# A hybrid attention, scan and expert kernel on eight cores: the identity loaded by itself, tile 0 normalized first, and more idle matmuls

## The chip, the cores and the metric

The kernel runs on all eight cores of one Trainium2 chip. Each core works on one of the eight sequences of the batch (512 tokens of 128 channels) with the same program and the same weights, and no core waits for another. The metric is the device time in microseconds of the slowest core. The TensorE clock has two levels, 1.2 and 2.4 GHz; the profile gives the clock that was granted, as a share of full.

## What is computed

```python
x = x + attn(layernorm(x))    # 16 heads of 8, rotary, keys j with 0 <= i - j <= 64
x = x + moe(layernorm(x))     # 8 experts, top 2: y = ((u * sigmoid(u)) * v) @ W3[e], u = x @ W1[e], v = x @ W2[e]
x = x + scan(layernorm(x))    # h = exp(d*A)*h + (d*x)*B;  y = h.C + D*x, over 512 tokens
x = x + moe(layernorm(x))     # the same experts
```

`qkv = x @ w_attn.T` is split in q, k and v; `scan` is a selective state space with 16 states for each of the 128 channels.

## The kernel before

The 512 tokens are four tiles of 128. Attention goes tile by tile. For tile n the steps are: `stat` (mean and variance on VectorE, the reciprocal root on GpSimd), `xn` (VectorE writes the normalized tile to `a_xn`, TensorE transposes it with the identity to `psT`, ScalarE copies it to `a_xnT`), `qkv` (TensorE, matmuls at L818 to L820), `rope` and `stack` (VectorE, GpSimd; q and k rotated and split in a high and a low half), `va` (ScalarE copies v out of PSUM), `tr` (TensorE transposes the stacks, ScalarE copies them), `m`/`red` (scores for the row maxima: TensorE puts the mask in with the matmul at L841, VectorE reduces), `q2`, `p`/`e` (scores again, exponentials on ScalarE), `v`, `yc`, `y`, `yt`, `out`. `wh` and `wl` split the weights of the experts in a high and a low half, on ScalarE and on VectorE or GpSimd. Experts are the steps `up`, `split`, `down`; the scan is in two halves of 256 tokens, with `decay`, `drive`, `state`, `gather` for eight pairs of channel groups each.

The order of all steps is written out by hand in one list, `SCHEDULE`. Every engine walks through this list and takes the steps that concern it, in that order; between engines there are semaphores only. So the place of a step in the list is its place in each engine's queue, and an engine that waits holds up all that stands behind.

A few steps matter here. `casts:0` is VectorE's alone: it makes the diagonal matrix `D_diag` (identity times D) and two one-column constants, all of use in the scan only; it waits for the load `first`. `wd:0` multiplies two small weights of the scan. The steps `fill:k` are TensorE's alone: `FILL` = 2 matmuls of a constant tile, 128x512, into a bank that nobody reads then. The same idle matmuls, eleven, open TensorE's program (L786). `xn:1` on VectorE waits until `xn:0` is transposed, since there is one `a_xn`.

The loads are issued by SyncE in this order: x tile 0, `first` (297 KB: qkv weights, identity and eight small arrays in one), x tile 1, x tiles 2 and 3, `second` (masks, 16-bit identities, projection), w1, w2, the scan's weights, w3. They all run on the core's one queue. Each load signals its own semaphore. On VectorE `stat:1` waits for x tile 1 and `stat:2` for tiles 2 and 3; the statistics of tile 0 stand ahead of the list.

```python
            pe.wait_ge(idle_made, 1)
            keep_busy(bank[0][:], 11)
            pe.wait_ge(*loaded["first"])
```

Of the kernel before, what the change touches and what calls it, by code (L numbers as in the profile page):

```python
# [66 lines left out]
SMALLS = (("cos", 4 * TILES), ("sin", 4 * TILES), ("nsin", 4 * TILES), ("iota", E), ("A", G), ("D", 1), ("dtb", 1), ("g", E))  # L67
FIRSTS = (("qkvT", 3 * C), ("ident", P), *SMALLS)
SECONDS = (("mask_q", P), ("mask_k", P), ("ident_bf", P // 2), ("ident16", P // 2), ("projT", C))
# [33 lines left out]
v:7 yt:2 up:1 split:0 split:1 wl:9 y:3 out:2 up:2 down:0 wh:9 yt:3 up:3 split:2 wh:10 down:1 up:4 wl:10 out:3 norm:3  # L103
down:2 split:3 up:5 wh:11 norm:4 norm:5 split:4 split:5 down:3 up:6 enter:1 wl:11 down:4 up:7 down:5 split:6 split:7
up:8 route:1 gates:1 up:9 down:6 split:8 up:10 down:7 norm:6 split:9 split:10 up:11 down:8 norm:7 norm:8 up:12 down:9
split:11 split:12 scan_in:0 up:13 down:10 delta_1:0 down:11 delta_2:0 up:14 parts:0 split:13 down:12 inputs_B:0 up:15
decay:0 drive:0 drive:1 split:14 state:0 down:13 decay:1 state:1 inputs_C:0 drive:2 decay:2 down:14 split:15 drive:3
decay:3 state:2 state:3 down:15 gather:0 norm:9 drive:4 drive:5 norm:10 norm:11 state:4 state:5 decay:4 decay:5
scan_in:1 gather:1 delta_1:1 drive:6 decay:6 drive:7 delta_2:1 inputs_C:1 gather:2 parts:1 fill:0 fill:1 state:6
state:7 decay:7 decay:8 inputs_B:1 drive:8 drive:9 decay:9 state:8 state:9 gather:3 scan_sum:0 decay:10 scan_out:0  # L110
decay:11 norm:12 norm:13 drive:10 drive:11 norm:14 state:10 decay:12 state:11 gather:4 decay:13 enter:2 decay:14
drive:12 drive:13 decay:15 state:12 state:13 up:16 drive:14 route:2 gather:5 up:17 drive:15 split:16 gates:2 up:18
down:16 split:17 split:18 state:14 up:19 down:17 split:19 state:15 up:20 down:18 gather:6 split:20 up:21 gather:7
scan_sum:1 down:19 split:21 scan_out:1 norm:15 norm:16 up:22 norm:17 down:20 up:23 split:22 enter:3 down:21 up:24
split:23 split:24 down:22 up:25 route:3 down:23 gates:3 up:26 down:24 split:25 up:27 down:25 split:26 split:27 up:28
down:26 up:29 split:28 down:27 up:30 down:28 split:29 split:30 up:31 down:29 split:31 down:30 down:31
"""
ORDER = tuple((step, int(k)) for step, k in (x.split(":") for x in SCHEDULE.split()))
FILL = 2

# [7 lines left out]
def layers(nc, sb, psum, sem, X, K, W, M, x_in, x_out, dram, groups, loaded):  # L128
# [185 lines left out]
    with nc.Block() as block:  # L314

        @block.vector
        def _(dve):
# [464 lines left out]
        def _(pe):  # L782
# [22 lines left out]
            def turned(n):  # L805
                pe.wait_ge(axn_ready, n + 1)
                free("xn", n)
                pe.transpose(psT[:, 0:P], axn[:], K["ident"]).then_inc(turn_up, 1)
# [267 lines left out]
        def _(sp):  # L1076
# [28 lines left out]
def build(nc, x_in, x_out, dram):  # L1105

    with ExitStack() as outer:
# [3 lines left out]
        def sem(name):  # L1111
# [11 lines left out]
        for n, s in (("w1", (P, E, HID)), ("w2", (P, E, HID)), ("w3", (P, E, HC, C))):  # L1123
# [100 lines left out]
```

## Time and profile before

| | us |
|---|---|
| median of 3 runs | 162.07 (161.38 to 162.21) |
| profiled execution, its own time | 161.57 |
| its span, slowest core (core 4) | 159.8 |
| spans of the eight cores | 155.8 to 159.8 |
| TensorE busy on core 4 | 137.2 (86%) |
| VectorE busy on core 4 | 124.7 (78%) |
| ScalarE busy on core 4 | 93.2 (58%) |
| GpSimd busy on core 4 | 81.2 (51%) |

All views are of core 4 unless they say otherwise. The span runs from the first to the last instruction of a core, and times in the trace count from its start. In the trace, PE is TensorE's matmul, PEld its weight load, DVE is VectorE, ACT ScalarE, POOL GpSimd, SPq the queue of SyncE from which loads are issued. A matmul's recorded duration has a tail in it, so a series of them is read by the starts.

### The profile page before, as it was taken

Reading aid. Unit: us, or ns where it says so; the run is one execution under the profiler, and the core shown is the slowest. Engines: PE = TensorE matmul, PEld = TensorE weight load, DVE = VectorE, ACT = ScalarE, POOL = GpSimd, SP = SyncE. Lnnn points to the kernel's source line nnn. Section 1 sums busy time; section 2 is a strip of 40 time slices with the busy share of each in tenths; the row PEclk is TensorE's granted clock in tenths of the full one; section 3 lists DMA queues with packets and bytes.
Section 4 is the critical chain, followed back from the end, with each engine's and each line's share of the span. In section 5 each row is a group of like instructions: output and inputs, shape, how many; then the busy total and the mean of one; then the engine's idle time right before and its main releaser. Section 6 shows DMA issues by size and latency. Waiting matters only on the chain.

```text
span 159.8 us, 4412 instructions; the slowest of 8 cores (155.8 to 159.8 us)
## 1 busy us (share of the span) xinstructions
PE 137.2 (86%) x1673; PEld 100.8 (63%) x1673; DVE 124.7 (78%) x334; ACT 93.2 (58%) x189; POOL 81.2 (51%) x92
## 2 busy tenths in 40 slices
PE   6567999979999999989987779397889999999972
PEld 2154665554578987879775445245467867889861
DVE  4376798899667695786789999989999968776672
ACT  3014139994599977456897436445765554545540
POOL 3453123244208979477134966068456985446350
PEclk9955699999999999999999999959999999999998
DMA  5999700000000000000000000000000000000001
GB/s 46 288 279 299 279 6 0 4 4 4 0 6 0 4 2 0 4 2 0 4 0 0 4 0 0 0 6 0 2 0 0 4 0 4 0 0 33 6 0 33
DMA packets 2116, 5.29 MB, mean 33 GB/s; under 512 B 240, under 2 KB 1328, under 8 KB 1712
## 3 DMA queue, kind: packets, MB, share of 16 engines
q1 hardware_dynamic: 1952, 4.96, 10.6%
q8 instruction: 13, 0.21, 0.6%
q10 hardware_dynamic: 144, 0.07, 0.1%
q14 instruction: 7, 0.06, 0.1%
HBM read 4.76 MB, written 0.26 MB: 31 GB/s over the span
## 4 chain that ended last, share of the span: by engine, by line
PE 54%; DVE 18%; ACT 12%; issue 7%; POOL 3%; DMA 3%; SPq 1%; DVEq 0%; ACTq 0%; POOLq 0%
PE bank L939 7%; PE bank L941 6%; PE bank L940 6%; PE bank L1019 6%; PE bank L841 5%; DVE m_hf L475 4%; ACT s_abar L764 4%; PE bank L979 3%; DMA X<-x_dram 3%; PE bank L987 3%; PE bank L981 3%; PE bank L898 2%; DVE a_mx L388 2%; PE bank L818 2%; PE bank L855 1%
## 5 line engine op out<-in xcount | busy, mean ns | idle before, releaser
L582 POOL TENSOR_TENSOR m_hl<-m_hf,m_hh 128x512 f16<-128x512 f32 x31 | 35.7, 1162 | 25.3 <-ACT m_hh L714 25.2
L475 DVE TENSOR_TENSOR m_hf<-m_su,bank 128x512 f32<-128x512 f32 x32 | 21.9, 683 | 13.5 <-ACT m_su L707 5.8
L707 ACT ACTIVATE m_su<-bank 128x512 f32<-128x512 f32 x32 | 19.1, 596 | 13.7 <-PE bank L941 13.4
L592 POOL TENSOR_TENSOR s_hc<-s_hst,s_Crep 128x512 f32<-128x512 f32 x16 | 20.2, 1271 | 13.3 <-DVE s_hst L546 7.5
L1019 PE MATMUL bank<-s_parts,k_sel 128*128 128x256 f16 x128 | 18.5, 287 | 6.6 <-ACT s_abar L764 5.5
L714 ACT CAST m_hh<-m_hf 128x512 f16<-128x512 f32 x32 | 19.6, 615 | 7.5 <-DVE m_hf L475 7.5
L493 DVE SCALAR_TENSOR_TENSOR X<-bank,m_gate,X 128x128 f32<-128x128 f32 x64 | 19.3, 344 | 2.8 <-PE bank L987 2.2
L764 ACT ACTIVATE s_abar<-bank,k_first 128x256 f32<-128x256 f32 (+1 forms) x32 | 13.4, 470 | 12.0 <-PE bank L1019 12.0
L979 PE MATMUL bank<-w_w3h,m_hh 128*128 128x128 f16 x128 | 17.7, 219 | 3.0 <-DVE X L493 2.0
L1019 PEld LDWEIGHTS bank<-s_parts,k_sel 128*128 128x128 f16 x128 | 11.7, 101 | 13.3 <-ACT s_abar L764 8.6
L939 PE MATMUL bank<-m_xh,w_w2h 128*128 128x256 f16 x64 | 17.5, 273 | 1.0 <-DVE m_hf L475 1.0
L939 PE MATMUL bank<-m_xh,w_w1h 128*128 128x256 f16 x64 | 17.5, 273 | 0.6 <-ACT m_su L707 0.4
L981 PE MATMUL bank<-w_w3l,m_hh 128*128 128x128 f16 x128 | 17.7, 219 | 0.0
L941 PE MATMUL bank<-m_xh,w_w2l 128*128 128x256 f16 x64 | 17.4, 273 | 0.0
L940 PE MATMUL bank<-m_xl,w_w2h 128*128 128x256 f16 x64 | 17.4, 273 | 0.0
L941 PE MATMUL bank<-m_xh,w_w1l 128*128 128x256 f16 x64 | 17.4, 273 | 0.0
L940 PE MATMUL bank<-m_xl,w_w1h 128*128 128x256 f16 x64 | 17.4, 272 | 0.0
L979 PEld LDWEIGHTS bank<-w_w3h,m_hh 128*128 128x128 f16 x128 | 12.4, 98 | 5.5 <-issue 3.5
L987 PE MATMUL bank<-w_w3h,m_hl 128*128 128x128 f16 x128 | 12.4, 219 | 0.9 <-POOL m_hl L582 0.9
L841 PE MATMUL bank<-k_second 128*128 128x512 bf16 x32 | 10.5, 411 | 2.5 <-DVE a_q2T L398 1.1
L981 PEld LDWEIGHTS bank<-w_w3l,m_hh 128*128 128x128 f16 x128 | 12.5, 98 | 0.2
L388 DVE TENSOR_REDUCE a_mx<-bank 128x4 f32<-128x512 f32 x16 | 10.3, 684 | 2.6 <-PE bank L855 2.5
(157 smaller groups left out, 293.6 us busy)
## 6 DMA issues: line engine op xcount, KB each, us to landing
w_w<-w_dram SPq DMA_DIRECT2D x3, 1024.0 KB, 11.7
k_sel<-sel_dram SPq DMA_DIRECT2D x1, 512.0 KB, 11.2
k_first<-first_dram SPq DMA_DIRECT2D x1, 297.0 KB, 4.9
k_second<-second_dram SPq DMA_DIRECT2D x1, 256.0 KB, 4.8
X<-x_dram SPq DMA_DIRECT2D x2, 64.0 KB, 3.4
X<-x_dram SPq DMA_DIRECT2D x1, 128.0 KB, 5.1
w_BC<-BC_dram SPq DMA_DIRECT2D x1, 128.0 KB, 11.0
out_dram<-X SPq DMA_DIRECT2D x1, 128.0 KB, 1.7
```

Source lines behind the costliest of these rows:

```text
L475: dve.tensor_tensor(hf[:, n % 2, :], su[:, n % 2, :], v, ALU.mult).then_inc(h_ready, 1)
L493: ins = dve.scalar_tensor_tensor(X[:, t0 + i, :], psY[:, i * P:(i + 1) * P], gate[:, b, i, e:e + 1], X[:, t0 + i, :], ALU.mult, ALU.add)
L582: pool.tensor_tensor(hl[:, n % 4].rearrange("p c t -> p (c t)"), hf[:, n % 2, :], hh[:, n % 4].rearrange("p c t -> p (c t)"), ALU.subtract ...
L592: pool.tensor_tensor(hc[:, k % 4], hst[:, p], Crep[:, s, :].unsqueeze(1).broadcast_to([P, 2, HT]), ALU.mult).then_inc(hc_ready, 1)
L714: act.copy(hh[:, n % 4].rearrange("p c t -> p (c t)"), hf[:, n % 2, :]).then_inc(hh_ready, 1)
L764: ins = act.activation(abar[:, p, j, first:], psE[:, j, first:], ACT.Exp, scale=W["A"][:, g:g + 1])
L939: pe.matmul(out, wh, xh[:, b, :], start=True, stop=False)
L940: pe.matmul(out, wh, xl[:, b, :], start=False, stop=False)
L941: return pe.matmul(out, wl, xh[:, b, :], start=False, stop=True)
L979: pe.matmul(out, hh[:, slot, c, tok], W["w3h"][:, e, c, :], start=(i == c == 0), stop=False, skip_group_check=True)
L981: pe.matmul(out, hh[:, slot, c, tok], W["w3l"][:, e, c, :], start=False, stop=False, skip_group_check=True)
L1019: ins = pe.matmul(bank[:, j, :], K["sel"][:, g * P:(g + 1) * P], parts[:, s, part, low, :], start=(low == 0), stop=(low == 1))
```

## The change

The identity `ident` leaves the combined load `first` (now 233 KB) and is a load of its own (64 KB), issued between x tile 0 and `first`. TensorE waits for `ident` before its first transpose and for `first` before the first `qkv`. TensorE opens with nine idle matmuls instead of eleven. There are six fill groups, of 2, 3, 3, 6, 2 and 2: the first three are in the opening, the last three are in the scan, where there were two groups of 2. The list `SCHEDULE` is written anew. Its opening puts `casts:0 xn:0` ahead of `stat:1 stat:2`; `casts:0` now waits for both loads. Later steps are exchanged at many places in attention and at a few in the rest.

```diff
-FIRSTS = (("qkvT", 3 * C), ("ident", P), *SMALLS)
+FIRSTS = (("qkvT", 3 * C), *SMALLS)

 SCHEDULE = """
-stat:1 xn:0 stat:2 qkv:0 xn:1 rope:0 qkv:1 va:0 stack:0 tr:0 va:1 xn:2 rope:1 wh:0 va:2 stack:1 m:0 qkv:2 red:0 m:1
-xn:3 rope:2 red:1 neg:0 tr:1 qkv:3 stack:2 e:0 q2:0 wh:1 m:2 red:2 p:0 rope:3 vz:0 tr:2 m:3 v:0 e:1 p:1 wh:2 wh:3 e:2
-red:3 neg:1 m:4 stack:3 q2:1 wl:0 yc:0 v:1 red:4 p:2 tr:3 y:0 p:3 m:5 e:3 yt:0 wl:1 v:2 red:5 yc:1 v:3 neg:2 m:6 wl:2
-wl:3 wl:4 q2:2 red:6 va:3 y:1 p:4 out:0 wh:4 wh:5 wh:6 wl:5 red:7 m:7 e:4 wl:6 yt:1 e:5 neg:3 p:5 out:1 norm:0 q2:3
-v:4 p:6 e:6 norm:1 norm:2 v:5 yc:2 wl:7 casts:0 wd:0 enter:0 p:7 y:2 route:0 e:7 up:0 gates:0 v:6 yc:3 wl:8 wh:7 wh:8
...
-scan_in:1 gather:1 delta_1:1 drive:6 decay:6 drive:7 delta_2:1 inputs_C:1 gather:2 parts:1 fill:0 fill:1 state:6
-state:7 decay:7 decay:8 inputs_B:1 drive:8 drive:9 decay:9 state:8 state:9 gather:3 scan_sum:0 decay:10 scan_out:0
+casts:0 xn:0 stat:1 stat:2 fill:0 qkv:0 va:0 xn:1 fill:1 rope:0 fill:2 qkv:1 xn:2 stack:0 tr:0 rope:1 xn:3 stack:1
+va:1 red:0 rope:2 va:2 wh:0 m:0 qkv:2 m:1 red:1 neg:0 tr:1 stack:2 qkv:3 e:0 q2:0 m:2 tr:2 red:2 rope:3 p:0 e:1 m:3
+vz:0 wh:1 red:3 p:1 neg:1 wh:2 va:3 v:0 e:2 wh:3 e:3 stack:3 q2:1 m:4 v:1 p:2 wl:0 tr:3 yc:0 wl:1 red:4 wl:2 wl:3 y:0
+p:3 wl:4 red:5 neg:2 m:5 yt:0 v:2 yc:1 v:3 wd:0 q2:2 m:6 red:6 p:4 out:0 wh:4 y:1 e:4 m:7 wl:5 wl:6 red:7 wh:5 yt:1
...
+drive:5 scan_in:1 norm:11 gather:1 state:4 state:5 delta_1:1 drive:6 decay:6 drive:7 delta_2:1 parts:1 fill:3 fill:4
+inputs_C:1 state:6 gather:2 decay:7 inputs_B:1 decay:8 fill:5 state:7 drive:8 drive:9 decay:9 gather:3 scan_sum:0
...
 """
-FILL = 2
+FILLS = (2, 3, 3, 6, 2, 2)

             def casts(k):
                 dve.wait_ge(*loaded["first"])
-                dve.tensor_scalar(W["D_diag"][:], K["ident"], W["D"], None, ALU.mult).then_inc(consts_made, 1)
+                dve.wait_ge(*loaded["ident"])
+                dve.tensor_scalar(W["D_diag"][:], K["ident"][:], W["D"], None, ALU.mult).then_inc(consts_made, 1)
...
-                keep_busy(bank[0][:], FILL)
+                keep_busy(bank[0][:], FILLS[k])
...
                 if n == 0:
+                    pe.wait_ge(*loaded["first"])
                     pe.wait_ge(pads_made, 2)
...
-            keep_busy(bank[0][:], 11)
-            pe.wait_ge(*loaded["first"])
+            keep_busy(bank[0][:], 9)
+            pe.wait_ge(*loaded["ident"])
...
             sp.dma_start(X[:, 0:1, :], x_in[:, 0:1, :]).then_inc(x_first, 16)
+            load("ident")
             load("first")
             sp.dma_start(X[:, 1:2, :], x_in[:, 1:2, :]).then_inc(x_second, 16)
```

## Rows read from the trace of the kernel before

**Rows 1.** Spans and mean granted clock of two of the eight cores.

```profile
core 1: 155.8 us, clock 1.000
...
core 4: 159.8 us, clock 0.955
```

**Rows 2.** Stretches of core 4, TensorE: length, busy (matmuls), granted clock, DMA share, GB/s.

```profile
8.00:9.00 1.00, 1.00 (x7) 0.89 0.84 246
9.00:18.00 9.00, 6.86 (x42) 0.50 0.97 310
18.00:19.00 1.00, 1.00 (x7) 0.50 0.72 295
...
104.00:106.00 2.00, 1.93 (x10) 0.59 0.00 0
```

**Rows 3.** Timeline of core 4, 0 to 11 us: start, duration, engine, line; [idle before <-releaser].

```profile
1.16 0.42 SPq L1079 DMA_DIRECT2D k_first<-first_dram  x1
1.64 0.42 SPq L1083 DMA_DIRECT2D X<-x_dram  x1
...
6.31 0.29 DVE L339 BATCH_NORM_STATS2 a_st<-X 128x6 f32<-128x128 f32 x1 [2.92 <-DMA X<-x_dram]
...
6.74 0.32 DVE L350 TENSOR_SCALAR a_xn<-X,a_mv,a_rstd 128x128 f32<-128x128 f32 x1
...
7.20 0.30 PE L808 MATMUL psT<-k_first,a_xn 128*128 128x128 f32 x1 [1.40 <-DVE a_xn L350]
7.90 0.67 PE L818 MATMUL bank<-k_first,a_xnT 128*128 128x256 f32 x2 [0.40 <-ACT a_xnT L652]
...
10.58 1.19 PE L818 MATMUL bank<-k_first,a_xnT 128*128 128x256 f32 x2 [1.25 <-ACT a_v L656]
```

**Rows 4.** Core 4, issue to landing: `first` (KB, us); the three loads of x.

```profile
k_first<-first_dram SPq DMA_DIRECT2D x1, 297.0 KB, 4.9
...
DMA to landing us min/median/max: 2.1/4.7/5.1
```

**Rows 5.** Timeline of core 4, TensorE, later instructions of the same kinds.

```profile
14.58 1.03 PE L841 MATMUL bank<-k_second 128*128 128x512 bf16 x2 [0.89 <-ACT a_qkT L661]
...
21.27 0.59 PE L841 MATMUL bank<-k_second 128*128 128x512 bf16 x2
...
99.50 1.04 PE L786 MATMUL bank<-a_idle 128*128 128x512 bf16 x4
```

**Rows 6.** Timeline of core 1, TensorE: the opening, and the fill of the scan.

```profile
1.21 4.88 PE L786 MATMUL bank<-a_idle 128*128 128x512 bf16 x11 [1.21 <-DVE a_idle L326]
...
9.54 0.67 PE L818 MATMUL bank<-k_first,a_xnT 128*128 128x256 f32 x2 [1.29 <-ACT a_v L656]
...
12.54 0.61 PE L841 MATMUL bank<-k_second 128*128 128x512 bf16 x2 [0.99 <-ACT a_qkT L661]
...
17.79 0.59 PE L841 MATMUL bank<-k_second 128*128 128x512 bf16 x2
...
96.00 1.04 PE L786 MATMUL bank<-a_idle 128*128 128x512 bf16 x4
96.87 0.60 PE L1019 MATMUL bank<-s_parts,k_sel 128*128 128x256 f16 x4
99.94 0.61 PE L1019 MATMUL bank<-s_parts,k_sel 128*128 128x256 f16 x4 [2.46 <-ACT s_abar L764]
```

**Rows 7.** Timeline of core 4, VectorE: the step `casts`.

```profile
43.34 0.28 DVE L379 TENSOR_SCALAR w_D_diag<-k_first 128x128 f32<-128x128 f32 x1
43.56 0.07 DVE L381 MEMSET w_shift<- 128x1 f32 x2
```

**Rows 8.** ScalarE: the second tile's copy on core 4, then `inputs_C:1` on core 1.

```profile
9.37 0.27 ACT L652 COPY a_xnT<-psT 128x128 f32<-128x128 f32 x1 [1.57 <-PE psT L808]
...
96.32 0.35 ACT L744 COPY s_Crep<-psT 128x256 f32<-128x256 f32 x1
```

More of the change, by code:

```diff
@@ L103 @@
[L103 to L107, printed above, removed]
@@ L113 @@
[L113 to L116, printed above, removed]
+casts:0 xn:0 stat:1 stat:2 fill:0 qkv:0 va:0 xn:1 fill:1 rope:0 fill:2 qkv:1 xn:2 stack:0 tr:0 rope:1 xn:3 stack:1
@@ new lines @@
+va:1 red:0 rope:2 va:2 wh:0 m:0 qkv:2 m:1 red:1 neg:0 tr:1 stack:2 qkv:3 e:0 q2:0 m:2 tr:2 red:2 rope:3 p:0 e:1 m:3
+vz:0 wh:1 red:3 p:1 neg:1 wh:2 va:3 v:0 e:2 wh:3 e:3 stack:3 q2:1 m:4 v:1 p:2 wl:0 tr:3 yc:0 wl:1 red:4 wl:2 wl:3 y:0
+p:3 wl:4 red:5 neg:2 m:5 yt:0 v:2 yc:1 v:3 wd:0 q2:2 m:6 red:6 p:4 out:0 wh:4 y:1 e:4 m:7 wl:5 wl:6 red:7 wh:5 yt:1
+wh:6 e:5 p:5 neg:3 out:1 q2:3 norm:0 norm:1 v:4 e:6 p:6 norm:2 v:5 yc:2 enter:0 e:7 p:7 y:2 route:0 up:0 yt:2 v:6 v:7
+gates:0 yc:3 wh:7 split:0 up:1 wh:8 wl:7 wl:8 split:1 out:2 y:3 up:2 wl:9 wh:9 yt:3 down:0 split:2 up:3 wh:10 down:1
@@ new lines @@
+out:3 up:4 wl:10 down:2 split:3 norm:3 up:5 down:3 norm:4 norm:5 wh:11 split:4 up:6 split:5 enter:1 down:4 up:7
+route:1 wl:11 split:6 up:8 down:5 split:7 gates:1 up:9 split:8 split:9 down:6 up:10 down:7 split:10 norm:6 up:11
+down:8 norm:7 norm:8 up:12 down:9 split:11 split:12 scan_in:0 up:13 down:10 delta_1:0 down:11 delta_2:0 up:14 parts:0
+split:13 down:12 inputs_B:0 up:15 decay:0 split:14 down:13 drive:0 drive:1 state:0 state:1 decay:1 inputs_C:0 down:14
+split:15 decay:2 drive:2 drive:3 state:2 state:3 decay:3 decay:4 down:15 norm:9 gather:0 norm:10 drive:4 decay:5
@@ new lines @@
+drive:5 scan_in:1 norm:11 gather:1 state:4 state:5 delta_1:1 drive:6 decay:6 drive:7 delta_2:1 parts:1 fill:3 fill:4
+inputs_C:1 state:6 gather:2 decay:7 inputs_B:1 decay:8 fill:5 state:7 drive:8 drive:9 decay:9 gather:3 scan_sum:0
+decay:10 state:8 state:9 scan_out:0 norm:12 norm:13 decay:11 drive:10 drive:11 decay:12 norm:14 gather:4 decay:13
+state:10 state:11 enter:2 decay:14 drive:12 drive:13 state:12 state:13 decay:15 up:16 route:2 up:17 drive:14 drive:15
+gates:2 split:16 up:18 split:17 split:18 gather:5 down:16 state:14 up:19 down:17 split:19 state:15 gather:6 up:20
@@ L117 @@
+down:18 up:21 gather:7 split:20 down:19 scan_out:1 scan_sum:1 norm:15 split:21 up:22 norm:16 norm:17 down:20 up:23
+enter:3 split:22 split:23 down:21 up:24 down:22 route:3 gates:3 up:25 split:24 split:25 down:23 up:26 down:24 up:27
+down:25 split:26 up:28 split:27 down:26 split:28 up:29 down:27 split:29 up:30 down:28 split:30 up:31 down:29 split:31
+down:30 down:31
 """
 ORDER = tuple((step, int(k)) for step, k in (x.split(":") for x in SCHEDULE.split()))
-FILL = 2
+FILLS = (2, 3, 3, 6, 2, 2)
 TURNS = [x for x in ORDER if x[0] in ("xn", "q2", "yt", "out", "enter", "route", "scan_in", "delta_1", "inputs_B",
@@ L807, in turned @@
                 free("xn", n)
-                pe.transpose(psT[:, 0:P], axn[:], K["ident"]).then_inc(turn_up, 1)
+                pe.transpose(psT[:, 0:P], axn[:], K["ident"][:]).then_inc(turn_up, 1)
             def qkv(n):
@@ L905, in turned_back @@
                 for r in range(HG):
-                    last = pe.transpose(psO[:, r * P:(r + 1) * P], yc[:, r * P:(r + 1) * P], K["ident"])
+                    last = pe.transpose(psO[:, r * P:(r + 1) * P], yc[:, r * P:(r + 1) * P], K["ident"][:])
                 last.then_inc(yo_up, 1)
@@ L911, in turned_sums @@
                 free("yt", n)
-                pe.transpose(psT[:, 0:P], yn[:], K["ident"]).then_inc(turn_up, 1)
+                pe.transpose(psT[:, 0:P], yn[:], K["ident"][:]).then_inc(turn_up, 1)
             def out(n):
@@ L926, in enter @@
                 for i in range(HTILES):
-                    ins = pe.transpose(psT[:, i * P:(i + 1) * P], xn[:, b, i, :], K["ident"])
+                    ins = pe.transpose(psT[:, i * P:(i + 1) * P], xn[:, b, i, :], K["ident"][:])
                 ins.then_inc(turn_up, 1)
@@ L994, in scan_in @@
                 for i in range(HTILES):
-                    ins = pe.transpose(psT[:, i * P:(i + 1) * P], sn[:, s, i, :], K["ident"])
+                    ins = pe.transpose(psT[:, i * P:(i + 1) * P], sn[:, s, i, :], K["ident"][:])
                 ins.then_inc(turn_up, 1)
@@ L1059, in scan_out @@
                 for i in range(HTILES):
-                    ins = pe.transpose(psT[:, i * P:(i + 1) * P], yT[:, s, i * P:(i + 1) * P], K["ident"])
+                    ins = pe.transpose(psT[:, i * P:(i + 1) * P], yT[:, s, i * P:(i + 1) * P], K["ident"][:])
                 ins.then_inc(turn_up, 1)
             pe.wait_ge(idle_made, 1)
-            keep_busy(bank[0][:], 11)
-            pe.wait_ge(*loaded["first"])
+            keep_busy(bank[0][:], 9)
+            pe.wait_ge(*loaded["ident"])
             take = {"fill": fill, "xn": turned, "qkv": qkv, "wd": scan_weights, "tr": turned_stacks, "m": maxima,
@@ L1115, in build @@
         K = {n: keep("k_" + n, list(s), dt) for n, s, dt in (
-            ("first", (P, FIRST), F32), ("second", (P, SECOND), F32), ("sel", (P, G * P), F16),
+            ("ident", (P, P), F32), ("first", (P, FIRST), F32), ("second", (P, SECOND), F32), ("sel", (P, G * P), F16),
             ("selT", (P, SUBS * QUARTER), F32),)}
@@ L1128, in build @@
         groups = {
-            "first": ("first",), "second": ("second",), "w1": ("w1",), "w2": ("w2",), "w3": ("w3",), "s": ("xd", "BC", "sel", "selT"),
+            "ident": ("ident",), "first": ("first",), "second": ("second",), "w1": ("w1",), "w2": ("w2",), "w3": ("w3",), "s": ("xd", "BC", "sel", "selT"),
         }
```

3 lines of the change are left out of this document (removed).

## The prediction

> **What bounds the kernel now.** I read the list of cores first, since the time is that of the slowest. Two of its rows are enough: core 1 keeps the full TensorE clock throughout and ends after 155.8 us; core 4 has a mean granted clock of 0.955 and ends after 159.8 us [rows 1]. They run the same program, so 4.0 us of the slowest core's span are not work that the others don't have. The stretches of core 4's TensorE say when: the granted clock falls in the slice from 8 to 9 us, stands at 0.50 of full (1.2 of 2.4 GHz) until 19 us, and is down once more near 104 us [rows 2]. Everything else in the profile is a chain that hands over between TensorE, VectorE and ScalarE, with no single engine to relieve. So I look at what TensorE did before each fall, and what each fall costs.
>
> The timeline of core 4 shows the first [rows 3]. TensorE's eleven idle matmuls end near 5.8 us; the first transpose of the normalized tile starts at 7.20, after 1.40 us of idle. It waits for `a_xn`, made by VectorE at 6.74. VectorE could not make it sooner, because `stat:1` stands ahead of `xn:0` in its order and waits until 6.31 for the second tile of x. That tile was issued at 1.64 and its landing took 4.7 us; the load `first`, with the identity in it, was issued at 1.16 and took 4.9, so it landed at 6.06 [rows 3, 4]. A second wait of TensorE, 1.25 us, comes ahead of the second `qkv` at 10.58, and this one runs at the low clock: its two 256-column matmuls take 1.19 us where the first pair took 0.67 [rows 3].
>
> What that costs is the distance to core 1 at the same instructions [rows 5, 6]. Second `qkv` (L818): 10.58 against 9.54, so 1.04 us late, nearly all from the loads. First mask matmuls (L841): 14.58 against 12.54, 2.04 late. The pair at 21.27 against 17.79: 3.48 late. Idle matmuls of the scan: 99.50 against 96.00, 3.50 late. End: 4.0 late. So on core 4 the late loads cost 1.04, the low clock early on 3.48 - 1.04 = 2.44, and the second fall 4.0 - 3.5 = 0.5 us. Those 2.94 us are what idle matmuls can win.
>
> **The change, part by part.**
>
> *The start.* The new order of VectorE begins `casts:0 xn:0 stat:1 stat:2`. Tile 0 no longer waits for tile 1. But `casts:0` waits for `first` (D lies in it) and for `ident`, and all of VectorE's queue stands behind that wait: `xn:0`, both `stat` steps, and by them GpSimd's roots and TensorE's first transpose. `first` is 64 KB smaller, but the 64 KB of `ident` go ahead of it in the same queue, and it is issued one place later, at 1.64 instead of 1.16, 0.48 us [rows 3]. Its landing is bounded by 6.06 (same bytes ahead of its end) and 6.54 (moved by the issue); nothing excludes a small gain, since the bytes per row change, but I see no row for one. I take 6.3. From there: 0.05 from landing to start (tile 1 landed at 6.34 by its 4.7 us, and VectorE started at 6.31, so nearly nothing), then the three instructions of `casts`, whose start-to-start step is 0.22 for the diagonal and 0.07 is taken for each memset [rows 7], together 0.36, then 0.46 from the start of `a_xn` to the transpose [rows 3]. 6.3 + 0.05 + 0.36 + 0.46 = 7.17, bounds 6.93 and 7.41, against 7.20 now. The start of the slowest core moves by nothing that counts, -0.03 (-0.27 to +0.21). At its old place, 43.34 on core 4, `casts` leaves the same 0.36 of VectorE free; it need not be on the path there, so this counts within the bounds for attention below.
>
> A rule speaks against a load of its own for the identity. The Trainium skill, page "DMA: Bandwidth & Descriptors", section "Rules for kernel authors", says to coalesce small transfers, since below 64 KB one pays mostly overhead; its section "Measured (HBM→SBUF, 128 partitions, SWDGE, issued from GpSimd)" has 0.95 us for 64 KB. By that page the landing would be at about 7.0 and the transpose at 7.9, an estimate 0.7 us later than the sum. The trace has only the combined load here and does not decide it.
>
> *The idle matmuls at the start.* Nine instead of eleven. The four of the scan take 1.04 us, and the next matmul starts 0.87 after the first of them: 0.22 each, and a tail of 0.17. The eleven at the start take 4.88 on core 1, (4.88 - 0.17)/11 = 0.43 each, the low clock [rows 6]. Two fewer end up to 0.86 us sooner. TensorE's wait ahead of its first transpose on core 4 grows from 1.40 to about 2 us. So I expect the clock to fall on the late cores as before. No row shows a wait of this length there with two matmuls fewer ahead of it.
>
> *The three new groups.* `fill:0` (2) stands between the transpose and `qkv:0`, where TensorE waits 0.40 us for ScalarE's copy [rows 3]. At the high clock its two take 0.44 and are as good as hidden. At the low clock they cost 0.86, so 0.46 on the path. `fill:1` and `fill:2` (3 and 3) stand ahead of `qkv:1`, in the wait of 1.25 to 1.29 us [rows 3, 6]: 1.31 at the high clock, hidden; 2.57 at the low one, 1.3 us on the path. That is the price. What it buys is a TensorE without a wait from the first transpose to the end of `qkv:1`, on core 4 some 6 us. In the trace of before the low clock lasts some ten us on core 4, with waits of 1.25 and 0.89 in it [rows 2, 3, 5]. With the wait filled I expect it to end near 12 us, as `qkv:1` begins.
>
> Core 4 then reads: transpose 7.2; `qkv:0` 7.9 to 9.2 (its end slow); transpose of tile 1 to 9.6; six idle matmuls at 0.43 to 12.2; `qkv:1` at the high clock, as on core 1 where 12.54 - 9.54 = 3.0 us lie between its start and the first mask matmuls [rows 6]: 15.2. From there core 1 needs 17.79 - 12.54 = 5.25 to the third pair: 20.45, against 21.27. Gain 0.8. If the clock is back only at 13 us, 0.4 less; if it never falls, 2.44.
>
> *Order on ScalarE and VectorE.* `va:0` now stands ahead of the copy for tile 1, so `qkv:1` waits 0.27 more (that copy [rows 8]) if the idle matmuls don't cover it; on core 4 they do. `xn:2` goes ahead of `stack:0`, 0.3 later for the first stack, and `xn:3` is off the place between `red:0` and `rope:2`, 0.3 sooner there. These cancel; 0.1 us stays, either sign. In the rest of attention `wd` moves up by some 14 us and `wl:1`, `wl:2` move on VectorE; total work is the same. 0, bounds -0.5 and +0.5.
>
> *The scan.* 6 + 2 idle matmuls instead of 2 + 2 ahead of `decay:7`, and 2 behind `decay:8`. The wait after `decay:7`, 2.46 us until ScalarE's `s_abar` [rows 6], hides the 0.87 of the four added at the high clock. `inputs_C:1` now follows `parts:1` on ScalarE: its 0.35 [rows 8] delays `decay:7`'s exponential, whose state is the second of a pair of scans on VectorE, so it is hidden; without that cover, +0.35. What is gained is the second fall, 0.5 us.
>
> Sum: -0.03 - 0.8 + 0.1 - 0.5 = -1.23 us. Profiled execution: 161.57 us, span 159.8, 1.77 around it. 159.8 - 1.23 + 1.77 = 160.34. The median of the runs, 162.07, is 0.5 above the profiled execution, so I forecast **160.8** on the scale of the median. A measurement of this kernel tells about 0.5% (0.8 us) from no change.
>
> **The rivals.**
> - *The clock never falls.* Speaks for it: core 1 has waits of 1.29 and 0.99 and keeps it [rows 6]; with the second filled there is little left. Against: the wait ahead of the first transpose is not filled but longer, and it precedes the fall. Gain 2.44 + 0.5, less 0.1: 162.07 - 2.84 = 159.2.
> - *The load of its own makes `first` late.* A place in the queue can cost more than its issue: tile 1, 64 KB, landed 0.28 after `first`, and tiles 2 and 3, issued 0.5 later again, near 7.2 by their 5.1 us [rows 3, 4], another 0.86. If `first` slips by that 0.86, to 6.9, all of VectorE slips, 0.6 more than I took: 160.8 + 0.6 = 161.4, no change. A landing at 7.8 makes it slower. The page's rule on small loads would end here.
> - *Slower.* One mechanism: nine matmuls are too few, the array is still at 1.2 GHz when the real work starts, and stays so to 13 us or beyond. The eight matmuls of the new groups then run at 0.43: +0.46 and +1.3, nothing gained by a shorter spell, less the 0.5 of the second fall: +1.3 us, 162.07 + 1.3 = 163.3. At 0.4 us of time for each us that the spell lasts beyond 12, it breaks even at 15.
> - *The change doesn't do what it says* is half in the forecast: tile 0 is normalized only after `first`. Were the wait harmless, because `first` lands by 5 us, as it does on core 1, that core gains some 0.4; the slowest doesn't.
>
> **How the numbers follow.** Forecast (shorter spell) 0.47, no fall 0.17, late `first` 0.18, slower mechanism 0.18 (of which 0.01 within the bound). The forecast's own range is 160.0 to 161.6: 0.4 for the end of the spell, 0.5 for the reordered attention, 0.2 for the start. The full range reaches to 159.0 for the case without a fall and to 163.0 for most of the slower one. Faster by over 0.5% (under 161.3): 0.17 and 0.41 of the 0.47, 0.58. Slower: 0.17. Within: 0.25.
>
> **What the profile will show.** Right: on the late cores VectorE's diagonal starts where `first` lands, after 6 us, and the first transpose at 7.0 to 7.4; the granted clock falls there between 7.5 and 10 and is back before 13; the third pair of mask matmuls of the slowest core starts at 20 to 21; no fall between 95 and 110. Wrong: a first transpose before 6 on every core (the start is gained), no core under 1.00 in the first 20 us (the rival without a fall), or idle matmuls of 0.43 up to 13 us and later (the slower one). A changed distance between 23 and 95 us would mean that the reordering, which I cost at nothing, has a size.

## The result, and the profile after

The kernel became faster: 159.55 us median (159.33 to 159.88, four runs) against 162.05, ratio 0.9844, 95% interval 0.9816 to 0.9872, so 2.5 us. The forecast was 160.8, a gain of 1.25. The time lies in the range (159.0 to 163.0), but the gain is double the forecast, and most of it comes from a place that the forecast costed at nothing.

First the list of cores of the kernel after; core 1 kept the clock before too, core 6 is the slowest now.

```profile
core 1: 154.8 us, clock 1.000
...
core 6: 157.1 us, clock 0.999
```

Against [rows 1], core 1 ends 1.1 us sooner (154.75 against 155.84), and the slowest span falls from 159.8 to 157.1. Before, core 1's matmuls ran at the high level from its first transpose on, so its gain can't come from the clock. The opening of core 6 (start, duration, engine, line; idle time before) answers to [rows 3]:

```profile
1.16 0.42 SPq L1082 DMA_DIRECT2D k_ident<-ident_dram  x1
...
1.63 0.42 SPq L1082 DMA_DIRECT2D k_first<-first_dram  x1
...
6.62 0.29 DVE L381 TENSOR_SCALAR w_D_diag<-k_ident,k_first 128x128 f32<-128x128 f32 x1 [3.45 <-DMA k_first<-first_dram]
6.83 0.34 DVE L351 TENSOR_SCALAR a_xn<-X,a_mv,a_rstd 128x128 f32<-128x128 f32 x1
...
7.32 0.45 PE L810 MATMUL psT<-k_ident,a_xn 128*128 128x128 f32 x1 [2.09 <-DVE a_xn L351]
...
7.56 1.06 PE L788 MATMUL bank<-a_idle 128*128 128x512 bf16 x2
...
8.42 1.06 PE L821 MATMUL bank<-k_first,a_xnT 128*128 128x256 f32 x2
...
10.12 0.42 PE L810 MATMUL psT<-k_ident,a_xn 128*128 128x128 f32 x1
...
10.34 2.77 PE L788 MATMUL bank<-a_idle 128*128 128x512 bf16 x6
...
12.90 0.83 PE L821 MATMUL bank<-k_first,a_xnT 128*128 128x256 f32 x2
...
21.09 0.59 PE L844 MATMUL bank<-k_second 128*128 128x512 bf16 x2
```

VectorE idles 3.45 us for the load `first`, although GpSimd had the root of tile 0 ready at about 4.2. The eight idle matmuls all run at 0.43 each, the 1.2 GHz level; the second `qkv` comes at 12.90. The third pair of mask matmuls starts at 21.09, against 21.27 on core 4 before [rows 5], so the opening of the slowest core won 0.18 us. From here on I compare distances between the same instructions.

Core 1 loses in the opening. Its rows, against [rows 6]:

```profile
5.97 0.45 PE L810 MATMUL psT<-k_ident,a_xn 128*128 128x128 f32 x1 [0.74 <-DVE a_xn L351]
6.21 1.06 PE L788 MATMUL bank<-a_idle 128*128 128x512 bf16 x2
7.06 1.06 PE L821 MATMUL bank<-k_first,a_xnT 128*128 128x256 f32 x2
...
8.98 1.81 PE L788 MATMUL bank<-a_idle 128*128 128x512 bf16 x6
10.63 0.59 PE L821 MATMUL bank<-k_first,a_xnT 128*128 128x256 f32 x2
...
13.56 0.60 PE L844 MATMUL bank<-k_second 128*128 128x512 bf16 x2 [0.19 <-ACT a_qkT L663]
```

The first pair of `qkv` takes 1.06 us, where the same core before has 0.75 and core 4 before 0.67 [rows 3]; the two idle matmuls ahead of it take 1.06 as well, the low level. The second `qkv` starts 1.09 us later than before (10.63 against 9.54), the first mask matmuls 1.02 later. Over the eight cores the third pair of mask matmuls starts between 17.75 and 21.27 before and between 18.81 and 21.11 after. And yet core 1 ends 1.1 us sooner. So 2.1 us were won behind the opening. Two places hold most of it, both on VectorE. The first is in attention. Kernel before, core 1, VectorE and then GpSimd:

```profile
30.57 1.66 DVE L429 SCALAR_TENSOR_TENSOR w_w3l<-w_w,w_w3h 128x512 f16<-128x512 f32 x1
32.16 0.41 DVE L398 COPY a_q2T<-psT 128x512 f16<-128x512 f16 x1
...
30.51 1.18 POOL L615 TENSOR_TENSOR w_w2l<-w_w,w_w2h 128x512 f16<-128x512 f32 x1 [3.91 <-ACT w_w L681]
```

Kernel after, core 1, VectorE:

```profile
28.11 0.68 DVE L431 SCALAR_TENSOR_TENSOR w_w3l<-w_w,w_w3h 128x512 f16<-128x512 f32 x1
...
31.61 0.42 DVE L400 COPY a_q2T<-psT 128x512 f16<-128x512 f16 x1
```

Before, `wl:2` (L429) starts 0.06 us after a subtraction of GpSimd (`w_w2l`, L615), takes 1.66 us where the same instruction takes 0.68 elsewhere, and the operand of the third `q2` (L398) stands behind it. GpSimd's subtraction ends at 31.69; from there to L398 it is 0.5 us. After, `wl:2` has another place and runs at 0.68. From the second such copy to the third it is 8.14 us before and 6.84 after; part of that is given back later (5.03 and 5.80 to the fourth). The new order also makes another pair meet: the second `m_xn` of the experts takes 1.18 us instead of 0.34 beside a subtraction of GpSimd. So that `wl:2` was held is read from the trace; how much of attention's gain it is by itself, no run shows.

The second place is where the scan's first half hands over to the second. Kernel before, core 1, VectorE and GpSimd:

```profile
91.54 2.38 DVE L546 TENSOR_TENSOR_SCAN s_hst<-s_abar,bank 128x512 f32<-128x512 f32 x2
94.30 1.17 DVE L507 TENSOR_SCALAR s_ez<-s_ez 128x256 f32<-128x256 f32 x1 [0.37 <-ACT s_ez L724]
...
97.95 0.29 DVE L518 TENSOR_SCALAR s_dlt<-s_lp 128x256 f32<-128x256 f32 x1
...
92.83 2.49 POOL L592 TENSOR_TENSOR s_hc<-s_hst,s_Crep 128x512 f32<-128x512 f32 x2 [1.84 <-DVE s_hst L546]
```

Kernel after, core 1:

```profile
91.57 2.32 DVE L548 TENSOR_TENSOR_SCAN s_hst<-s_abar,bank 128x512 f32<-128x512 f32 x2
93.92 0.36 DVE L509 TENSOR_SCALAR s_ez<-s_ez 128x256 f32<-128x256 f32 x1
...
96.76 0.30 DVE L520 TENSOR_SCALAR s_dlt<-s_lp 128x256 f32<-128x256 f32 x1
...
92.86 2.55 POOL L594 TENSOR_TENSOR s_hc<-s_hst,s_Crep 128x512 f32<-128x512 f32 x2 [2.08 <-DVE s_hst L548]
```

From the pair of scans to `s_dlt` it is 6.41 us before and 5.19 after, on every core: 1.22 less. Of it 0.4 is that the clamp (L507, now L509) no longer waits for ScalarE's `s_ez`, since the decays ahead of it stand earlier in the new order. The other 0.8 is the clamp itself, 1.17 against 0.36. GpSimd's two products take 1.26 each, so the second one runs from 94.1 to 95.3; the clamp before starts inside it and ends with it. The clamp after starts at 93.92, ahead of it.

### The profile page after: what moved, and what is told of

It is laid out like the page before. It is cut to its first block, busy times and chain, and to the rows that moved or that the text cites. A ratio compares the mean times of both kernels' runs of the same rounds, so it can differ in the third digit from the quotient of the medians.

```text
span 157.1 us, 4442 instructions; the slowest of 8 cores (154.8 to 157.1 us)
## 1 busy us (share of the span) xinstructions
PE 136.8 (87%) x1684; PEld 101.2 (64%) x1685; DVE 123.9 (79%) x334; ACT 93.0 (59%) x189; POOL 80.6 (51%) x92
## 4 chain that ended last, share of the span: by engine, by line
PE 35%; DVE 18%; POOL 17%; ACT 12%; issue 11%; DMA 3%; SPq 1%; DVEq 0%; POOLq 0%; ACTq 0%
POOL s_hc L594 8%; POOL m_hl L584 4%; PE bank L942 4%; PE bank L844 4%; PE bank L944 4%; PE bank L943 4%; DVE s_hst L553 3%; DMA k_first<-first_dram 3%; DVE m_hf L477 3%; PE bank L982 2%; ACT m_su L709 2%; PE bank L788 2%; DVE a_mx L390 2%; PE bank L990 2%; PE bank L984 2%
## 5 line engine op out<-in xcount | busy, mean ns | idle before, releaser
L709 ACT ACTIVATE m_su<-bank 128x512 f32<-128x512 f32 x32 | 19.1, 598 | 12.9 <-PE bank L944 12.7
L1022 PE MATMUL bank<-s_parts,k_sel 128*128 128x256 f16 x128 | 17.2, 274 | 3.4 <-ACT s_abar L766 3.0
L672 ACT ACTIVATE a_prob<-bank 128x512 f32<-128x512 f32 x16 | 8.7, 595 | 5.4 <-PE bank L883 5.4
```

Of the source, the lines that this page charges most:

```text
L709: act.activation(su[:, n % 2, :], u, ACT.Silu, scale=1.0 / W_UP["w1"]).then_inc(su_ready, 1)
L1022: ins = pe.matmul(bank[:, j, :], K["sel"][:, g * P:(g + 1) * P], parts[:, s, part, low, :], start=(low == 0), stop=(low == 1))
```

## The experiments

The trace suggested two theories. "Order": the gain is the order of attention and of the scan, and shows on cores at full clock too. "Clock": it is the idle matmuls and the early start. The ratios below are to the kernel before, run on the same chip beside each, with 95% intervals. Beside the first four runs the kernel before took 161.04 us, and 161.06 to 161.34 beside the others, while the times expected of the first four were reckoned from its 162.05 above; so expectation and result are compared by their ratios.

**The opening alone.** Loads, nine idle matmuls, groups of 2, 3 and 3 and the change's order to the first `q2`, then the old order.

```diff
-stat:1 xn:0 stat:2 qkv:0 xn:1 rope:0 qkv:1 va:0 stack:0 tr:0 ... e:0 q2:0
+casts:0 xn:0 stat:1 stat:2 fill:0 qkv:0 va:0 xn:1 fill:1 rope:0 fill:2 qkv:1 ... e:0 q2:0
...
-FILL = 2
+FILLS = (2, 3, 3, 2, 2)
```

> The change's loads, nine idle matmuls, its first three groups and its order up to the first q2; from there the old order with two groups of 2 in the scan. Theory order (the gain comes from the new order of attention and scan, about 2.1 us, and the opening gives little): 161.3 to 162.0 us, since the slowest core reaches the second q2 copy only 0.4 us sooner than before. Theory clock (the gain is a shorter low clock at the start): 159.8 to 160.3, nearly all of the change's gain.

Measured: 161.21 us, ratio 1.0006 (0.9979 to 1.0033); 161.3 to 162.0 was 0.995 to 1.000. The opening as a whole gains nothing that can be told. Its slowest core has the first transpose at 7.30 and the second `qkv` at 12.87, as core 6 above.

**The rest alone.** Old loads and old opening, the change's order from there on, groups of 6, 2 and 2 in the scan, `casts:0` at its old place.

```diff
 stat:1 xn:0 stat:2 qkv:0 xn:1 rope:0 qkv:1 ... e:0 q2:0
-wh:1 m:2 red:2 p:0 rope:3 vz:0 tr:2 ...
+m:2 tr:2 red:2 rope:3 p:0 e:1 m:3 vz:0 ...
...
-FILL = 2
+FILLS = (6, 2, 2)
```

> The old loads, eleven idle matmuls and old order up to the first q2; from there the change's order and its groups of 6, 2 and 2 in the scan. Theory order: 159.6 to 160.2, 2.1 us less from the order and some of the second fall's 0.4; a core that keeps the clock ends near 153.9. Theory clock: 161.5, the second fall's 0.5 alone.

Measured: 158.98 us, ratio 0.9869 (0.9806 to 0.9932), where "order" had 0.985 to 0.989: all of the gain within the intervals. "Clock" falls as the explanation of the change.

**The scan's order alone.** The kernel before, with only the stretch `decay:0` to `enter:2` in the change's order and groups of 2 and 2.

```diff
-decay:3 state:2 state:3 down:15 gather:0 norm:9 drive:4 drive:5 norm:10 norm:11 state:4 state:5 decay:4 decay:5
-scan_in:1 gather:1 delta_1:1 ...
+state:2 state:3 decay:3 decay:4 down:15 norm:9 gather:0 norm:10 drive:4 decay:5 drive:5 scan_in:1 norm:11 gather:1
+state:4 state:5 delta_1:1 ...
```

> The kernel before with only the steps from the first decay to the third enter in the change's order, groups of 2 and 2 as before. Theory order: 160.8, 1.2 us less, of which 0.8 is VectorE's clamp of s_ez falling from 1.17 us to 0.36 and 0.4 is the earlier copy of s_xnT; on every core the time from the clamp to the first scan of the second half shrinks from 5.2 to 4.4. Theory clock: 162.0, no change.

Measured: 159.51 us, ratio 0.9899 (0.9854 to 0.9944), where 160.8 was 0.992. From clamp to `s_dlt` it is 2.84 to 2.86 us on all cores, 3.65 before, and the clamp takes 0.36. From VectorE's third pair of reductions (`red`, at 18.82 us on core 1 before) to the end a core at full clock needs 136.04 us against 137.02: 1.0 us.

**Attention's order alone.** The kernel before, with only the stretch from the first `q2` to `decay:0` in the change's order.

> The kernel before with the change's order between the first q2 and decay:0 alone; opening, loads, idle matmuls and the scan's order as before. Theory 'order': the distance from the second q2 operand to the third (q2T#1 to q2T#2), 8.14 us before, falls to about 6.8, some of it is given back after, and on core 1 the first decay's neighbourhood (first s_hst) is reached 0.9 us sooner; from there all as before (3.65 from clamp to s_dlt). Time -0.9 us, ratio about 0.994. Rival 'clock': the gain of the change is one of the clock only, ratio 1.000 and the distance from q2T#1 to s_hst#0 the same on cores at full clock (57.7 us).

Measured: 160.12 us, ratio 0.9935 (0.9888 to 0.9983). Core 4, at full clock here, has 6.83 us between the second and third copy, as foreseen, and needs 136.18 us from the third pair of reductions to the end, 0.84 less than 137.02. With the scan's 0.98 this makes 1.82; the rest alone had 1.84 and the whole change 2.11. The 0.3 that is left is not the order's. The opening alone has it too, in front of the old attention: core 1 needs 136.64 us there, and 67.21 instead of 67.52 from the second copy to the scan's fifth pair of states. Most of it is one idle time of VectorE in the experts. The same instruction on core 1 of the kernel before and of the opening alone (the idle time stands in brackets):

```profile
64.57 0.69 DVE L475 TENSOR_TENSOR m_hf<-m_su,bank 128x512 f32<-128x512 f32 x1 [0.36 <-DVE m_gate L94]
...
64.08 0.69 DVE L477 TENSOR_TENSOR m_hf<-m_su,bank 128x512 f32<-128x512 f32 x1
```

The 0.36 us stand there on all eight cores of the kernel before and also with the scan's, attention's or all of the later order exchanged. They are gone with the new loads and opening, and also in the kernel with its clamps as `tensor_tensor` (below), which has the old ones. What removes them stays open.

**What holds the clamp.** Three kernels. In the first, GpSimd waits for the second clamp before its product of the sixth pair; nothing else differs from the kernel before.

```diff
                 pool.wait_ge(C_ready, s + 1)
+                if k == 5:
+                    pool.wait_ge(ez_clamped, 2)
```

> The kernel before; GpSimd waits for the second clamp of s_ez before it starts the product of the sixth pair of states (L592), nothing else is changed. Before, core 1: that product runs from 94.05 to 95.3, the clamp starts at 94.30 and takes 1.17 us, s_dlt follows 3.65 us after the clamp's start. Theory 'held by GpSimd': the clamp takes 0.36, the distance to s_dlt falls to about 2.85, the product runs after the clamp; time -0.8 us, ratio 0.995. Rival: the clamp is slow for another reason (its data, ScalarE beside it), stays at 1.17, and the product is only later: ratio 1.000 or above.

Core 1 of this kernel, VectorE and then GpSimd:

```profile
94.75 0.29 DVE L507 TENSOR_SCALAR s_ez<-s_ez 128x256 f32<-128x256 f32 x1 [0.37 <-ACT s_ez L726]
...
96.16 0.67 DVE L512 SCALAR_TENSOR_TENSOR s_lp<-s_ez 128x256 f32<-128x256 f32 x1
...
97.78 0.29 DVE L518 TENSOR_SCALAR s_dlt<-s_lp 128x256 f32<-128x256 f32 x1
...
95.27 1.27 POOL L594 TENSOR_TENSOR s_hc<-s_hst,s_Crep 128x512 f32<-128x512 f32 x1 [0.72 <-DVE s_ez L507]
```

The clamp takes 0.29: GpSimd was what held it. But the product, now from 95.27 to 96.54, meets the next VectorE instruction of this kind, L512, which takes 0.67 instead of 0.41. From the clamp to `s_dlt` it is 3.03 us, not 2.85: of 0.81 us, 0.62 are won. The times, 160.31 against 161.06, come without an interval; the verdict rests on the rows.

In the second, the kernel before has its clamps as `tensor_tensor` against a constant tile.

```diff
-dve.tensor_scalar(ez[:], ez[:], E_MAX, None, ALU.min).then_inc(ez_clamped, 1)
+dve.tensor_tensor(ez[:], ez[:], lid[:], ALU.min).then_inc(ez_clamped, 1)
```

> The kernel before; its two clamps of s_ez are written as tensor_tensor min against a constant tile instead of tensor_scalar, everything else as before. Before, core 1: the second clamp starts at 94.30, takes 1.17 us, and s_dlt follows 3.65 after it. Theory: the stall belongs to the one-input form of the instruction; the two-input form runs at its usual 0.42 beside GpSimd and the distance falls to about 2.9, 0.75 us less: ratio 0.995. Rival: any VectorE instruction with all its operands in SBUF is held up there, so the distance stays at 3.65 (ratio 1.000).

```profile
94.58 1.29 DVE L511 TENSOR_TENSOR s_ez<-s_ez,s_lid 128x256 f32<-128x256 f32 x1 [0.37 <-ACT s_ez L728]
```

The theory is refuted: on core 1 the form with two inputs is held just as long, the distance is 3.78, and the ratio is 0.9987 (0.9943 to 1.0031). The rival holds.

The third delays the clamp in the best version (below) by a memset, so that it would meet the product again.

```diff
+                if s == 1:
+                    dve.memset(spare[:], 0.0)
                 dve.tensor_scalar(ez[:], ez[:], E_MAX, None, ALU.min).then_inc(ez_clamped, 1)
```

> Base is the version with casts:0 late (157.13 us). One memset of 128x512 fp32 into a spare tile is added on VectorE just ahead of the clamp of s_ez in the second half of the scan, so that the clamp starts after GpSimd's second product of the pair (L594) has begun. Base, core 1: clamp 0.36 us, from the clamp to s_dlt (L520) 2.84, from the pair of scans to s_dlt 5.18. Theory 'blocked': a VectorE instruction of this kind that starts while GpSimd works on SBUF waits for the end of GpSimd's instruction. Then the clamp (or the memset itself) is recorded with about 1.1 us, its end falls on the end of GpSimd's product, and the distance from the pair of scans to s_dlt grows to about 6.4, 1.2 more. Rival 'only its own time': it grows by the memset's 0.2 to 0.45 and the clamp stays at 0.36. Time: +1.2 us (ratio to before about 0.983) against +0.3 (0.977).

Core 1: VectorE, then the group of GpSimd's two products in this stretch (durations in ns, shortest, median, longest).

```profile
93.73 0.48 DVE L511 MEMSET a_spare<- 128x512 f32 x1 [0.16 <-ACT s_ez L729]
94.13 0.23 DVE L512 TENSOR_SCALAR s_ez<-s_ez 128x256 f32<-128x256 f32 x1
...
L597 POOL TENSOR_TENSOR s_hc<-s_hst,s_Crep x2: 1265/1496/1727, 92.5 to 93.8; 128x512 f32<-128x512 f32 x2
```

Neither theory came out in full. The memset started 0.08 us before the second product could, and this time the product was held: 1.73 us instead of 1.27 (1.32 in the base), while VectorE ran unhindered. The product's end, 95.49, lies 1.28 us after the memset's. The distance from the scans to `s_dlt` grew to 5.59, by no more than the delay, as the rival said; and the time, 157.56 (0.9806, 0.9714 to 0.9898), can't be told from the base. Together the three show that the two engines take turns here, and that the one which starts first goes first, whichever it is.

The Trainium skill has this rule on its page "SBUF — State Buffer", section "Who interferes with whom": VectorE and GpSimd share a port pair, the first to issue has it for its whole instruction, and the other one blocks; VectorE instructions with two SBUF inputs meet a GpSimd instruction that reads SBUF, and `tensor_scalar` can meet it too. The rows agree in both directions: 1.17 against 0.36 and 1.29 against 0.43 for VectorE, 1.73 against 1.27 for GpSimd. What went first in the last case was a memset, a form that the rule as told here doesn't name.

**`casts:0` late.** The change, with `casts:0` back ahead of `enter:0`, so that nothing on VectorE waits for `first` ahead of `xn:0`.

```diff
-casts:0 xn:0 stat:1 stat:2 fill:0 qkv:0 ...
+xn:0 stat:1 stat:2 fill:0 qkv:0 ...
...
-norm:2 v:5 yc:2 enter:0 e:7 ...
+norm:2 v:5 yc:2 casts:0 enter:0 e:7 ...
```

> The change with casts:0 back at its old place ahead of the first enter, so that VectorE normalizes tile 0 without waiting for the load first. If that wait holds the start up, the first transpose comes at 5.1 to 5.4 instead of 7.3 and the first qkv as soon as first has landed, near 6.9 instead of 8.4: 158.1 to 158.6 us, 1.2 less than the change. If the wait only moves to qkv, with as long a low clock: 159.2, 0.3 less.

Measured: 157.13 us, ratio 0.9756 (0.9714 to 0.9798). The first theory's 158.1 to 158.6 was a ratio of 0.976 to 0.979, so it came out at its lower edge; the interval lies below that of the change. The first transpose starts at 4.89 to 5.22 on the eight cores, the first `qkv` at 5.67 to 6.71. Its list of cores, the fastest and the slowest, and TensorE on core 7:

```profile
core 3: 153.3 us, clock 1.000
...
core 5: 154.5 us, clock 1.000
```

```profile
1.21 4.02 PE L788 MATMUL bank<-a_idle 128*128 128x512 bf16 x9 [1.21 <-DVE a_idle L327]
5.22 0.45 PE L810 MATMUL psT<-k_ident,a_xn 128*128 128x128 f32 x1
5.46 0.69 PE L788 MATMUL bank<-a_idle 128*128 128x512 bf16 x2
6.18 0.67 PE L821 MATMUL bank<-k_first,a_xnT 128*128 128x256 f32 x2
...
8.19 1.46 PE L788 MATMUL bank<-a_idle 128*128 128x512 bf16 x6
9.48 0.59 PE L821 MATMUL bank<-k_first,a_xnT 128*128 128x256 f32 x2
```

The transpose follows the nine idle matmuls without a wait, the pair of idle matmuls behind it takes 0.69 and that of `qkv` 0.67, where core 6 above has 1.06 for each. On every one of the eight cores the six idle matmuls take 1.46 and the second `qkv` starts between 9.04 and 10.30, where the change has 12.90 on its slowest core. So the wait for `first` ate what the early start was worth.

**The same without the idle matmuls of the opening**, `fill:0`, `fill:1` and `fill:2` left out.

> The version with casts:0 late (157.13 us) without the three groups of 2, 3 and 3 idle matmuls in the opening. Theory 'the early start keeps the clock': all waits of TensorE there are short once tile 0 is normalized at 4.7 us, so no core falls with or without the idle matmuls; time the same or up to 0.6 us less, since six idle matmuls of 1.31 us stand in a wait of about 1.3. Rival 'the idle matmuls keep the clock': without them the wait ahead of the second qkv (1.3 us) lets the granted clock fall on some cores; slowest core 1 to 2.5 us longer, ratio 0.982 to 0.99.

Measured: 158.92 us, ratio 0.9895 (0.9849 to 0.9941). Core 5, the slowest at 156.9 us:

```profile
8.68 0.47 PE L809 MATMUL psT<-k_ident,a_xn 128*128 128x128 f32 x1 [1.08 <-DVE a_xn L350]
9.98 1.22 PE L820 MATMUL bank<-k_first,a_xnT 128*128 128x256 f32 x2 [0.82 <-ACT a_xnT L653]
```

After waits of 0.57, 1.08 and 0.82 us the clock is at its lower level, while core 0 keeps it and ends at 152.9. The rival holds: the two ratios lie 1.4% apart, with intervals that don't touch, so the idle matmuls are worth some 2.2 us once the start is early.

**Fewer of them**: one in the third group instead of three.

```diff
-FILLS = (2, 3, 3, 6, 2, 2)
+FILLS = (2, 3, 1, 6, 2, 2)
```

> The version with casts:0 late, with one idle matmul instead of three in the third group, so 2, 3 and 1 in the opening. Theory: the six idle matmuls of the second and third group (1.46 us) are longer than the wait that they fill, the version without any had its core at full clock 0.4 us sooner; with four the clock still holds and the slowest core gains 0.2 to 0.4: 0.974 to before. Rival: TensorE then waits again ahead of the second qkv and the granted clock falls on some cores, as without any: 0.98 to 0.99.

Measured: 157.75 us, ratio 0.9777 (0.9709 to 0.9845): no gain that can be told. On core 0 the second `qkv` starts 1.30 us after the second transpose, with six idle matmuls 1.46 (core 7 above): of the 0.43 taken away 0.16 reaches `qkv`, and the rest was hidden behind something else. The same core has a fall of the clock in the experts, which the version with six shows on no core of its profile; whether the two matmuls have to do with it stays open. Stretches of core 0 (length, busy, granted clock):

```profile
114.00:116.00 2.00, 1.82 (x13) 0.72 0.03 8
116.00:118.00 2.00, 2.00 (x11) 0.50 0.00 0
```

**The scan's idle matmuls alone.** The kernel before with groups of 6 and 2.

> The kernel before with 6 + 2 idle matmuls in the scan instead of 2 + 2, order as before. Theory 'second fall': the five cores of before that fall between 101 and 108 us keep the clock there and reach the end 0.4 to 0.5 us sooner; cores at full clock are unchanged; ratio 0.997. Rival 'the order keeps it': the wait is still there at its length, the fall stays, ratio 1.000; the four added matmuls (0.87 us) are hidden in the wait behind them either way.

Measured: 161.19 us, ratio 1.0001 (0.9959 to 1.0043). Before, five of the eight cores have a granted clock under 1.00 between 100 and 108 us (for core 4 see [rows 2]); here none has. Core 3, slow in the opening, needs 131.81 us from the second copy for `q2` to the end, as core 1 before (131.82), where core 4 before needed 132.28. The same holds up to VectorE's last instruction on all eight: 129.8 to 129.9 us from the second copy, as on core 1 before, where the five had 130.2 to 130.7. So the second fall is gone and 0.46 us with it on such a core; the time of the slowest core varies by more than that with the opening.

**Eleven idle matmuls.** The change with eleven at the start instead of nine.

```diff
-            keep_busy(bank[0][:], 9)
+            keep_busy(bank[0][:], 11)
```

> The change with eleven idle matmuls at the start instead of nine, casts:0 still first. On core 1 of the change the nine end at 5.2 us, the transpose waits 0.74 and the idle and real matmuls behind it take 0.43 each until 9.4 us, so the second qkv starts at 10.63, where before, with eleven and no wait, it started at 9.54. Theory 'two too few': on the cores where the load with D lands by 5.3 us the wait is gone, the idle matmuls behind the first transpose take 0.22, the second qkv starts at 9.4 to 9.7, and these cores end 1.0 us sooner, at about 153.8; the slowest cores still wait for the load and gain at most part of it; time 0 to 1 us less than the change (ratio to before 0.978 to 0.985). Rival: the low clock there comes from the wait for the load alone and two more idle matmuls change nothing on any core: 0.984, core 1 at 154.8.

Core 1:

```profile
1.21 4.18 PE L788 MATMUL bank<-a_idle 128*128 128x512 bf16 x11 [1.21 <-DVE a_idle L327]
6.23 0.30 PE L810 MATMUL psT<-k_ident,a_xn 128*128 128x128 f32 x1 [0.84 <-DVE a_xn L351]
6.37 0.59 PE L788 MATMUL bank<-a_idle 128*128 128x512 bf16 x2
...
9.69 0.70 PE L821 MATMUL bank<-k_first,a_xnT 128*128 128x256 f32 x2
```

Measured: 157.98 us, ratio 0.98 (0.9727 to 0.9872); the interval holds that of the change. TensorE waits longer for the first transpose than in the change (0.84 against 0.74), yet all behind it runs at the high level, the second `qkv` starts at 9.69 instead of 10.63, and the core ends at 154.0. The same holds on all eight cores of this run. But the two matmuls are not shown to be the cause: in the opening alone, with nine, core 3 waits 0.77 us for its transpose and has its next two idle matmuls 0.21 apart and the second `qkv` at 9.29. So nine and a wait of this length don't always bring the low level, and one execution each can't tell their share from chance. How much eleven are worth on the slowest cores this run doesn't say either, since `first` landed by 5.9 us on all of its cores and at 6.5 to 6.9 on six of the change's.

## Why the prediction was right in its sign and wrong in its size

*What bounds it.* The reading of [rows 1] was right that 4.0 us of the slowest core are late loads and clock, and wrong in what it left out: "everything else" was taken as a chain with nothing to relieve. The chain held stalls of 0.8 and 1.0 us in single VectorE instructions (the clamp and `wl:2`), which a comparison with their like would have shown.

*The start.* Forecast: landing 6.3, first transpose 7.17, bounds 6.93 and 7.41. Measured on the slowest core: 6.6 and 7.32. Right, and with it the statement that all of VectorE stands behind `casts:0`. The page of the Trainium skill "DMA: Bandwidth & Descriptors", weighed there, gave a landing of 7.0 and a transpose at 7.9 by its rule on small transfers; the trace lies between that and my sum, nearer to the sum.

*The low clock.* Forecast -0.8, third pair at 20.45. Measured 21.09, -0.18, so this term was four times too large. The stretch was drawn right (six idle matmuls, 2.56 us from 10.34; back by 12.9), but the transpose came 0.15 later, and the reading "transpose 7.2, `qkv:0` 7.9" left out the 0.46 that the paragraph ahead of it had priced for `fill:0` at the low level: from transpose to `qkv` it is 1.10 now, 0.70 before. From the second `qkv` to the first masks it took 2.93 (3.0 forecast) and on to the third pair 5.26 (5.25).

*Order on ScalarE and VectorE in the opening.* Forecast +0.1. From the second `qkv` to the first masks core 1 needs 3.00 us before and 2.93 after; nothing larger than that is seen apart from the clock.

*The rest of attention, and the order in the scan.* This is the step that failed: "total work is the same. 0, bounds -0.5 and +0.5", and in the scan no gain but the clock's. The work is the same, its duration isn't. Measured on core 1, from the third pair of reductions to the end: 134.91 us against 137.02, -2.11. The exchange in attention alone is worth 0.84, the one in the scan 0.98; the 0.3 that is left is VectorE's idle time in the experts, which is gone with the new opening and whose cause is open. In the scan 0.4 was to be had from the trace of before (the clamp's wait for ScalarE), and 0.8 from the clamp's duration; that this 0.8 is GpSimd's hold is shown, for attention it is argued from the trace.

*The scan's idle matmuls.* Forecast -0.5, measured -0.46 with them alone, and no fall on any core between 100 and 108 us in the change. Right.

*The sum.* Slowest span: -0.18 for the opening, -1.8 for the order, -0.3 for VectorE's idle time, -0.4 for the second fall make -2.7, which is 159.8 to 157.1. The forecast had -0.73, 0 and -0.5.

*The rivals.* "The clock never falls" is what `casts:0` late brings, not the change. The "late `first`" had it at 6.9; it landed at 6.6 on the slowest core and at up to 6.9 on two others. Of the mechanism of "slower" a part did occur: the new groups at 0.43 behind the first transpose, on core 1 for 1.0 us; it was outweighed by the order. That nine matmuls were too few is not shown. The sign of the forecast is in the main luck: it is owed to that order, which it had at nothing, while the opening, where it expected most, gave no measurable gain.

*What would show it.* The forecast named a changed distance between 23 and 95 us as the sign that the reordering has a size. It is there: from the second copy for `q2` to the scan's fifth pair of states 67.52 us before and 66.80 after (0.3 of it the idle time, since the later order with the old opening has 67.13), and the larger part just behind 95.

## What to carry to other kernels

When steps are exchanged, list for each VectorE instruction its shortest and longest duration: one that takes two or three times its usual may be held by GpSimd; look for an instruction of GpSimd that started just ahead of it. A reordering can free it, or hold another. Before an operation is put first in a queue, look at everything it waits for: a constant that is needed 80 us later cost the kernel the early start for which its loads were split. Judge idle matmuls by the durations of the matmuls behind them on every core, the fastest too.

## What was not expected of the hardware

The granted clock of a stretch doesn't show every low spell. Core 1 of the kernel after has this row for the stretch from 8 to 9 us, in which an idle matmul still takes 0.43 and `qkv`'s 128-column pairs 0.64 (0.39 at 2.4 GHz):

```profile
8.00:9.00 1.00, 1.00 (x7) 1.00 0.72 246
```

Core 6, the slowest, has a mean of 0.999 by the same record. Read durations beside the clock. The eleven matmuls at the start of core 1 before are such a case too [rows 6]: 0.43 each, with a mean clock of 1.000 [rows 1].

A second finding is how little it takes to turn who waits: in the kernel before the clamp started some 0.2 us after GpSimd's product and lost 0.8; with 0.4 us less ahead of it it loses nothing; and a memset that came 0.08 us before the product cost GpSimd 0.46 and VectorE nothing.
